# A perceiver layer on one core: sparse mask ahead of the last factors, key weights and context first in the opening, more dummy TensorE work in the tail

## The chip, the cores and the metric

The kernel runs on one core of one Trainium2 chip. Its metric is device time in microseconds (us). The engines are TensorE (PE; its weight loads are listed as PEld), VectorE (DVE), ScalarE (ACT), GpSimd (POOL) and SyncE (SP), which issues the transfers.

## What is computed

A latent x of 64 rows by 512 goes through cross attention over a context of 6272 rows (32 query heads, 8 key/value heads of 128, rotary positions on q and k), then a sparse mixing layer, then a hyper-connection layer with a Sinkhorn iteration. Cut to what matters:

```python
q, k, v = ln(x) @ wq, ctx @ wk, ctx @ wv               # 32 heads, 8 heads, 8 heads of 128
attn = softmax(rope(q) @ rope(k).T / sqrt(128) + mask)  # 64 x 6272 per head
x = x + (attn @ v) @ wo
mix = (w1 @ w2.T) * sparse_mask                         # 512 x 512
x = x + gelu(ln(x) @ mix + b2)
xn = ln(x); r = rms(xn)
logits = r @ [W_res, W_pre, W_post].T + bases           # 24 per row
H_res = sinkhorn(logits[:16] / 0.1, 50 iterations)      # 4 x 4 per row
x = x + H_res, H_pre, H_post applied to the 4 streams of xn
```

## The kernel before

Most products are split: a value is kept as a high part (rounded to fp32r) and a low part (what is left), and each product is three matmuls, high by high, high by low, low by high (`split_matmul`, L529). ScalarE makes the high parts (an activation with Copy), VectorE or GpSimd the low parts (a subtraction).

The context is worked in 7 blocks of 896 rows, 7 tiles of 128 each. A block has 4 units of two key/value heads, a unit has two slots, one for each head (h counts them from 0 to 55). In a slot TensorE computes two halves of scores, and fills the time with projections for the next unit and with the P.V product of the head before. VectorE adds the mask and keeps the running minimum, ScalarE takes the exponentials and writes two fp16 planes, which SP transposes with a transfer (`turn_probs`, L400). The rescaling factor of each head goes to DRAM as a row and comes back spread over all partitions (`row_of_factors` L408, `spread_factors` L414); VectorE reads that in `acc_scale` (L1184) one slot later. Every engine's order is written out by hand, and semaphores tie them together. SP's transfers form one queue in the order of the program.

Opening. SP (L426 to L446) loads x, the identity, weight stage 0 (the keys' weights of heads 0 and 1), context tiles 0 to 3, the rope tables, tiles 4 to 6, the query rope table, then stages 3, 1, 2, the attention mask, stages 4 to 8 and small tables. Stage 3k holds key or value weights, 3k+1 and 3k+2 query weights. ScalarE (L866 to L874) makes wk_hi (`w_hi(0)`), ct_hi of tiles 0 to 6, wv_hi (`w_hi(1)`), then parts of keys and queries. GpSimd (L1033 to L1040) makes wk_lo, rotates key pieces 0 and 1, makes wv_lo (`w_lo(1)`), rotates piece 2, the first query group, piece 3, the second group. VectorE (L1213 to L1224) splits context tiles 0 to 3, copies xnT, splits tiles 4 to 6, and makes the rope products. TensorE (L683 to L695) transposes xn, projects key pieces 0 to 2, query group 0, key piece 3, query group 1, and enters the slots; the first slot begins with scores (which need qt_lo) and the first value projection (which needs wv_lo, L558).

Last block. SP (L490 to L526) issues, after each head's planes and its row of factors, the spread of the factors and then one load of the tail's weights: parts 0 and 1 of wo, w1, w2t, and in slot h = 6 the sparse mask (L514). Slot 7 begins with parts 2 and 3 of wo (L494 to L496). In slot 7 TensorE computes w1 by w2t in four pieces (`pe_mix`, L666), and VectorE multiplies each by the mask (L1260, `fill`), between its other steps: piece 0 comes before the masking of the second half of the scores. Then l_inv, the low part of wo part 2, piece 2, `acc_scale` of h = 54, and the normalising of acc follow on VectorE.

Tail. TensorE projects out (L719, L720), does 20 dummy transposes (`keep_awake`, L678), transposes xn (L739), does 4 dummies, and multiplies by the mix in two halves (L748). VectorE and ScalarE make xf, TensorE transposes it and computes the logits (L756); about 55 us of Sinkhorn steps on VectorE and the output follow.

## Time and profile before

| | us |
|---|---|
| median of 3 runs | 1008.31 |
| lowest, highest | 1007.52, 1008.56 |
| the profiled execution | 1007.76 |
| its span, first to last instruction | 1005.6 |
| TensorE busy | 919.8 |
| VectorE busy | 731.8 |
| ScalarE busy | 614.0 |
| GpSimd busy | 333.2 |

A row of the timeline is: start, duration, engine, line, operation, out<-in with shapes and types, how many in a row; in brackets, the idle time of the engine before it and what ended that. "SPq" rows are transfers being issued; their duration is that of the issue. A row of the windows view has the stretch, its length, the busy time of each engine with the number of its instructions, then TensorE's granted clock (1.00 is full speed), the share of the 16 DMA engines and GB/s.

### The profile page before, as it was taken

The numbers are of one execution on the slowest core, as the hardware profiler recorded it, in microseconds if no ns is written. First come the engines' busy times: TensorE is split into PE (matmuls) and PEld (weight loads), VectorE is DVE, ScalarE is ACT, GpSimd is POOL, SyncE is SP. The second block draws the span as 40 slices with busy tenths as digits, with TensorE's granted clock in tenths as the row PEclk, the third lists the DMA queues.
The fourth block names the chain that finished last, engine by engine and source line by source line (L and its number), as shares of the span: only waits on it lengthen the run. The fifth ranks groups of instructions, "written<-read, shape, count | busy, mean of one in ns | idle before, by whom it ended". The sixth has DMA issues, their size and how long they took to land. (4 is left out here: it accounts for less than half of the span.)

```text
span 1005.6 us, 16998 instructions
## 1 busy us (share of the span) xinstructions
PE 919.8 (91%) x6009; PEld 851.0 (85%) x6009; DVE 731.8 (73%) x1463; ACT 614.0 (61%) x1002; POOL 333.2 (33%) x259
## 2 busy tenths in 40 slices
PE   5999999999999999999999999999999999988400
PEld 4999998999989999999999999999998998956300
DVE  6466668676787677777786777867778777756787
ACT  3366657666676677666686666766667667644200
POOL 3453552233443223443323443323344324500000
PEclk9999999999999999999999999999999999999655
DMA  9679648564545645555455655755654575692000
GB/s 280 143 124 183 128 85 170 96 108 82 115 80 102 117 68 111 100 108 99 79 104 101 106 96 87 114 96 101 88 114 79 116 155 91 80 267 83 0 0 6
DMA packets 272708, 107.13 MB, mean 107 GB/s; under 512 B 219248, under 2 KB 264048, under 8 KB 272624
## 3 DMA queue, kind: packets, MB, share of 16 engines
q1 hardware_dynamic: 272624, 106.06, 54.9%
q8 instruction: 47, 0.77, 0.3%
q14 instruction: 37, 0.30, 0.1%
HBM read 54.45 MB, written 0.19 MB: 54 GB/s over the span
## 5 line engine op out<-in xcount | busy, mean ns | idle before, releaser
L1021 POOL TENSOR_TENSOR rc<-rc,rs 128x512 f32<-128x512 f32 x112 | 133.8, 1194 | 338.0 <-DVE rs L1137 338.0
L531 PE MATMUL p_kv<-wv_hi,ct_hi 128*128 128x256 f32 x784 | 222.0, 283 | 0.0
L533 PE MATMUL p_kv<-wv_hi,ct_lo 128*128 128x256 f32 x784 | 222.0, 283 | 0.0
L532 PE MATMUL p_kv<-wv_lo,ct_hi 128*128 128x256 f32 x784 | 221.9, 283 | 0.0
L1025 POOL TENSOR_TENSOR kt_lo<-rc,kt_hi 128x512 fp32r<-128x512 f32 x112 | 159.7, 1426 | 164.2 <-ACT kt_hi L799 164.2
L1153 DVE SCALAR_TENSOR_TENSOR planes<-scores,planes 128x896 f16<-128x896 f32 x112 | 128.1, 1143 | 111.8 <-ACT planes L826 110.2
L531 PE MATMUL p_kv<-ct_hi,wk_hi 128*128 128x512 f32 x448 | 164.0, 366 | 6.4 <-DVE ct_lo L1105 6.2
L532 PE MATMUL p_kv<-ct_lo,wk_hi 128*128 128x512 f32 x448 | 163.4, 365 | 0.0
L533 PE MATMUL p_kv<-ct_hi,wk_lo 128*128 128x512 f32 x448 | 163.2, 364 | 0.0
L1169 DVE CUSTOM_DVE_ANT_0 scores<-p_s,mask_sb,n_run 128x896 f32<-128x896 f32 x112 | 128.4, 1146 | 41.1 <-PE p_s L533 38.9
L531 PEld LDWEIGHTS p_kv<-wv_hi,ct_hi 128*128 128x128 f32 x784 | 150.3, 192 | 0.0
L533 PEld LDWEIGHTS p_kv<-wv_hi,ct_lo 128*128 128x128 f32 x784 | 150.2, 192 | 0.0
L532 PEld LDWEIGHTS p_kv<-wv_lo,ct_hi 128*128 128x128 f32 x784 | 150.2, 192 | 0.0
L799 ACT ACTIVATE kt_hi<-rc 128x512 fp32r<-128x512 f32 x112 | 63.9, 571 | 122.0 <-POOL rc L1021 122.0
L819 ACT ACTIVATE scores<-scores,n_run 128x896 f32<-128x896 f32 x112 | 115.5, 1031 | 0.0
L531 PE MATMUL p_o<-pt_hi,v_hi 128*128 128x256 f32 x392 | 111.4, 284 | 1.2 <-ACT pt_hi L809 1.2
L533 PE MATMUL p_o<-pt_hi,v_lo 128*128 128x256 f32 x392 | 110.8, 283 | 0.0
L532 PE MATMUL p_o<-pt_lo,v_hi 128*128 128x256 f32 x392 | 110.7, 282 | 0.0
L1135 DVE TENSOR_TENSOR rc<-p_kv,cos_sb 128x512 f32<-128x512 f32 x112 | 69.3, 619 | 56.2 <-POOL kt_lo L1025 28.5
L826 ACT ACTIVATE planes<-scores 128x896 f16<-128x896 f32 x112 | 106.5, 951 | 3.5
L809 ACT ACTIVATE pt_hi<-turned 128x896 fp32r<-128x896 f16 x112 | 105.5, 942 | 1.5 <-DMA turned<-planes 1.5
L809 ACT ACTIVATE pt_lo<-turned 128x896 fp32r<-128x896 f16 x112 | 105.4, 941 | 0.0
(181 smaller groups left out, 1690.8 us busy)
## 6 DMA issues: line engine op xcount, KB each, us to landing
ctx_raw<-in_ctxT SPq DMA_DIRECT2D x49, 256.0 KB, 6.8
stage<-in_wq SPq DMA_DIRECT2D x16, 512.0 KB, 6.8
fac_all<-fac_row SPq DMA_DIRECT2D x55, 128.0 KB, 4.6
turned<-planes SPq DMA_TRANSPOSE x224, 3.0
cos_sb<-in_cosT SPq DMA_DIRECT2D x7, 448.0 KB, 4.0
sin_sb<-in_sinT SPq DMA_DIRECT2D x7, 448.0 KB, 4.7
mask_sb<-in_mask SPq DMA_DIRECT2D x14, 224.0 KB, 3.8
stage<-in_wk SPq DMA_DIRECT2D x4, 512.0 KB, 5.2
```

Source lines behind the costliest of these rows:

```text
L531: nc.tensor.matmul(out, w_hi, x_hi, start=start, stop=False)
L532: nc.tensor.matmul(out, w_hi, x_lo, start=False, stop=False)
L533: return nc.tensor.matmul(out, w_lo, x_hi, start=False, stop=stop)
L799: nc.scalar.activation(kt_hi[:, i // 2, f], rc[:, f], ACT.Copy).then_inc(k_hi_ready, 1)
L809: nc.scalar.activation(dst[:, :, q], turned[:, i, plane, :, :], ACT.Copy, scale=1.0 / LIFT).then_inc(ready, 1)
L819: nc.scalar.activation(scores[:, i, :], scores[:, i, :], ACT.Exp, bias=n_run[:, b % 2, c], scale=-1.0, accum_out=rsum[:, c]).then_inc(prob ...
L826: nc.scalar.activation(planes[:, i, 0, :], scores[:, i, :], ACT.Copy, scale=LIFT).then_inc(plane_hi_ready, 1)
L1021: nc.gpsimd.tensor_tensor(rc[:, f], rc[:, f], rs[:, f], ALU.add).then_inc(k_rotated, 1)
L1025: nc.gpsimd.tensor_tensor(kt_lo[:, i // 2, f], rc[:, f], kt_hi[:, i // 2, f].bitcast(F32), ALU.subtract).then_inc(k_lo_ready, 1)
L1135: nc.vector.tensor_tensor(rc[:, f], src[:, 0:n], cos_sb[:, f], ALU.mult)
L1153: nc.vector.scalar_tensor_tensor(out=planes[:, i, 1, :], in0=scores[:, i, :], scalar=LIFT, in1=planes[:, i, 0, :], op0=ALU.mult, op1=ALU.s ...
L1169: nc.vector.tensor_tensor_reduce(out=scores[:, i, :], in0=p_s[:, :, :].rearrange("p f n -> p (f n)")[:, 0:BK], in1=mask_sb[:, :], scale=-1 ...
```

## The change

It has three parts.

In the last block SP issues the spread of the factors after the load of the tail's weights instead of before it; in slot h = 6 the spread moves behind the sparse mask and, into the next slot, behind wo parts 2 and 3.

In the opening ScalarE issues context tiles 0 to 3, and SP tiles 4 to 6, rope, stages 1 and 2, the query table, stages 3, 4, 5, the mask, stages 6 to 8. The key weights of head 0 are split before those of head 1, with semaphores of their own. The first two key pieces use a new order of matmuls (`pe_project_first`): all high by high, then low weights by high context, then high weights by low context, each with its own wait. `w_hi(1)` and `w_lo(1)` move behind the first query group on ScalarE and GpSimd. VectorE copies xnT ahead of all context tiles. Twelve dummy transposes come before the first projection.

In the tail the 20 dummies become 36, and 28 new ones follow the product with the mix.

```diff
+        def load_ctx(queue, b, t):
+            need(queue, ctx_hi_ready, KT * (b - 1) + t + 1)
+            need(queue, ctx_lo_ready, KT * (b - 1) + t + 1)
+            queue.dma_start(ctx_raw[:, t, :, :], ...).then_inc(ctx_loaded[t], 16)
...
             load_stage(0)
-            load_ctx(0, 0)
-            load_ctx(0, 1)
-            load_ctx(0, 2)
-            load_ctx(0, 3)
+            for t in range(4, KT):
+                load_ctx(sp, 0, t)
             load_rope(0)
-            for t in range(4, KT):
-                load_ctx(0, t)
+            load_stage(1)
+            load_stage(2)
             sp.dma_start(qtab[:, :, :], A["qrope"]).then_inc(qtab_loaded, 16)
             load_stage(3)
-            load_stage(1)
-            load_stage(2)
+            load_stage(4)
+            load_stage(5)
             load_mask(0)
-            for n in range(4, 9):
+            for n in range(6, 9):
                 load_stage(n)
...
                     load_wo(2)
                     load_wo(3)
+                    spread_factors(HKV * NB - 2)
...
                 if h < HKV - 1:
                     row_of_factors(HKV * (NB - 1) + h)
-                    spread_factors(HKV * (NB - 1) + h)
                 if h < 2:
                     load_wo(h)
...
                 elif h == 6:
                     sp.wait_ge(k_projected, 16 * NB)
                     sp.dma_start(smask_sb, ...).then_inc(smask_loaded, 16)
+                if h < HKV - 2:
+                    spread_factors(HKV * (NB - 1) + h)
...
+        def pe_project_first(pe, i):
+            tiles = (i + 1) * KT // 2 + 1 - i
+            cols = key_piece(i)
+            out = p_kv[i][:, 0:cols.stop - cols.start]
+            pe.wait_ge(w_first_hi, 1)
+            pe.wait_ge(ctx_hi_ready, tiles)
+            for c in range(DC):
+                nc.tensor.matmul(out, wk_hi[:, c, 0:DH], ct_hi[:, c, cols], start=(c == 0), stop=False)
+            pe.wait_ge(w_first_lo, 1)
+            for c in range(DC):
+                nc.tensor.matmul(out, wk_lo[:, c, 0:DH], ct_hi[:, c, cols], start=False, stop=False)
+            pe.wait_ge(ctx_lo_ready, tiles)
+            for c in range(DC):
+                last = nc.tensor.matmul(out, wk_hi[:, c, 0:DH], ct_lo[:, c, cols], start=False, stop=(c == DC - 1))
+            last.then_inc(k_projected, 1)
...
-            if i == 0 and isinstance(b, int) and b == 0:
+            if i == (2 if g == 0 else 0) and b == 0:
                 pe.wait_ge(w_lo_ready, 2 * g + 1)
...
+            keep_awake(12)
             for i in range(3):
                 pe_project_k(pe, 0, 0, i)
...
             project_out(18, HQ).then_inc(pe_step, 1)
-            keep_awake(20)
+            keep_awake(36)
...
                 last.then_inc(pe_step, 1)
+            keep_awake(28)
             pe.wait_ge(dve_step, DVE_XF)
...
-            w_hi(0)
-            for t in range(KT):
+            for t in range(4):
+                load_ctx(act, 0, t)
+            act.wait_ge(stage_loaded[0], 16)
+            nc.scalar.activation(wk_hi[:, :, 0:DH], stage[0][:, :, 0:DH], ACT.Copy).then_inc(w_first_hi, 1)
+            for t in range(4):
                 ctx_hi(0, t)
+            nc.scalar.activation(wk_hi[:, :, DH:SC], stage[0][:, :, DH:SC], ACT.Copy).then_inc(w_hi_ready, 1)
+            for t in range(4, KT):
+                ctx_hi(0, t)
+            act_k_hi(act, 0, 0, 0)
+            act_k_hi(act, 0, 0, 1)
+            act_k_hi(act, 0, 0, 2)
+            q_hi(0)
             w_hi(1)
-            for i in range(3):
-                act_k_hi(act, 0, 0, i)
-            q_hi(0)
             act_k_hi(act, 0, 0, 3)
             q_hi(1)
...
-            w_lo(0)
+            pool.wait_ge(stage_loaded[0], 16)
+            pool.wait_ge(w_first_hi, 1)
+            nc.gpsimd.tensor_tensor(wk_lo[:, :, 0:DH], ...).then_inc(w_first_lo, 1)
+            pool.wait_ge(w_hi_ready, 1)
+            nc.gpsimd.tensor_tensor(wk_lo[:, :, DH:SC], ...).then_inc(w_lo_ready, 1)
             rotate(0, 0, 0)
             rotate(0, 0, 1)
-            w_lo(1)
             rotate(0, 0, 2)
             rotate_q(0)
+            w_lo(1)
             rotate(0, 0, 3)
             rotate_q(1)
...
-            for t in range(4):
-                ctx_lo(0, t)
             dve.wait_ge(pe_step, PE_XNT)
             step(nc.vector.tensor_copy(xnT[:, :, :].rearrange("p c n -> p (c n)"), p_o[:, 0:DC * TOK]), DVE_XNT)
-            for t in range(4, KT):
+            for t in range(KT):
                 ctx_lo(0, t)
```

## Rows read from the trace of the kernel before

**Rows 1.** The page, part 1: busy time, share and instructions of TensorE.
```profile
PE 919.8 (91%) x6009; PEld 851.0 (85%) x6009; DVE 731.8 (73%) x1463; ACT 614.0 (61%) x1002; POOL 333.2 (33%) x259
```

**Rows 2.** The timeline, 0 to 36 us, of ScalarE, TensorE and GpSimd.
```profile
6.25 1.06 ACT L855 ACTIVATE wk_hi<-stage 128x1024 fp32r<-128x1024 f32 x1 [4.23 <-DMA stage<-in_wk]
...
9.83 0.63 ACT L860 ACTIVATE ct_hi<-ctx_raw 128x512 fp32r<-128x512 f32 x1 [0.25 <-DMA ctx_raw<-in_ctxT]
...
12.25 0.76 PE L531 MATMUL p_kv<-ct_hi,wk_hi 128*128 128x512 f32 x1 [5.39 <-DVE ct_lo L1105]
...
24.85 2.39 POOL L1003 TENSOR_TENSOR wv_lo<-stage,wv_hi 128x1024 fp32r<-128x1024 f32 x1
...
31.82 0.72 POOL L1013 TENSOR_TENSOR qt_lo<-rq,qt_hi 128x256 fp32r<-128x256 f32 x1 [0.59 <-ACT qt_hi L864]
...
32.59 0.79 PE L531 MATMUL p_s<-kt_hi,qt_hi 128*128 128x512 f32 x1 [1.93 <-POOL qt_lo L1013]
...
35.00 0.41 PE L531 MATMUL p_kv<-wv_hi,ct_hi 128*128 128x256 f32 x1
```

**Rows 3.** The windows view, four stretches of the opening.
```profile
12.25:15.30 3.05, 3.05 (x7) 2.45 (x8) 1.62 (x3) 1.72 (x3) 0.00 (x0) 1.00 1.17 306
15.30:21.30 6.00, 6.00 (x30) 5.26 (x29) 4.43 (x7) 1.86 (x3) 1.64 (x2) 1.00 1.09 301
28.90:32.30 3.40, 1.76 (x16) 1.62 (x15) 0.00 (x0) 0.65 (x2) 2.43 (x3) 1.00 0.34 41
32.60:35.00 2.40, 2.40 (x7) 2.11 (x7) 1.27 (x3) 0.52 (x1) 1.70 (x2) 0.50 0.00 0
```

**Rows 4.** The timeline, 875 to 912 us, of SP, VectorE, TensorE and ScalarE.
```profile
875.90 1.04 SPq L412 DMA_DIRECT2D fac_row<-fac  x1
880.21 0.32 SPq L417 DMA_DIRECT2D fac_all<-fac_row  x1
880.58 0.43 SPq L514 DMA_DIRECT2D wk_f_hi<-in_smask  x1
...
883.15 9.20 SPq L406 DMA_TRANSPOSE turned<-planes  x1
...
889.22 0.69 DVE L1260 TENSOR_TENSOR wk_f_lo<-p_kv,wk_f_hi 128x512 f32<-128x512 f32 x1 [10.13 <-DMA wk_f_hi<-in_smask]
...
895.23 1.36 PE L662 MATMUL p_s<-ident,l_inv 128*128 128x128 f32 x8 [3.66 <-DVE l_inv L1290]
...
898.27 0.42 DVE L1193 TENSOR_TENSOR acc<-acc,fac_all 128x256 f32<-128x256 f32 x1
...
911.24 1.90 ACT L838 ACTIVATE wo_hi_wk<-wo_rope 128x2048 fp32r<-128x2048 f32 x1
```

**Rows 5.** Transfers by line (KB, median us to landing); windows view, 885 to 895.
```profile
fac_all<-fac_row SPq DMA_DIRECT2D x55, 128.0 KB, 4.6
...
wk_f_hi<-in_smask SPq DMA_DIRECT2D x1, 1024.0 KB, 8.5
...
wo_rope<-in_wo SPq DMA_DIRECT2D x1, 1024.0 KB, 5.9
...
885.00:895.00 10.00, 6.58 (x31) 4.16 (x29) 4.88 (x9) 3.83 (x5) 0.00 (x0) 1.00 1.05 375
```

**Rows 6.** The timeline of TensorE, 921 to 939 us; windows view, 926.6 to 930.
```profile
921.84 2.34 PE L681 MATMUL p_s<-ident 128*128 128x128 f32 x20
...
927.47 3.19 PE L748 MATMUL p_o<-wk_f_lo,xnT 128*64 128x256 f32 x8
930.49 1.89 PE L748 MATMUL p_kv<-wk_f_lo,xnT 128*64 128x256 f32 x8
936.27 0.46 PE L739 MATMUL p_f<-ident,xf 64*128 64x64 f32 x4 [3.88 <-DVE xf L1099]
937.33 1.05 PE L756 MATMUL p_o<-wf_sb,xnT 128*64 128x24 f32 x8 [0.60 <-DVE mv L1363]
...
926.60:930.00 3.40, 3.40 (x10) 1.96 (x11) 0.42 (x1) 0.00 (x0) 0.00 (x0) 0.50 0.00 0
```

More of the change, by code:

```diff
@@ L288, in perceiver @@
         acc_lo_ready = sem("acc_lo_ready")
+        w_first_hi = sem("w_first_hi")
+        w_first_lo = sem("w_first_lo")
         w_hi_ready = sem("w_hi_ready")
@@ L366, in perceiver @@
         block = ctx.enter_context(nc.Block())
+        def load_ctx(queue, b, t):
+            need(queue, ctx_hi_ready, KT * (b - 1) + t + 1)
+            need(queue, ctx_lo_ready, KT * (b - 1) + t + 1)
+            queue.dma_start(ctx_raw[:, t, :, :],
+                         A["ctxT"][:, bass.ds(b * BK + t * P, P)].rearrange("(c p) n -> p c n", p=P)
+                         ).then_inc(ctx_loaded[t], 16)
         @block.sync
@@ L390, in load_rope @@
                 sp.dma_start(sin_sb[:, :], A["sinT"][:, bass.ds(b * BK, BK)]).then_inc(rope_loaded, 16)
-            def load_ctx(b, t):
-                need(sp, ctx_hi_ready, KT * (b - 1) + t + 1)
-                need(sp, ctx_lo_ready, KT * (b - 1) + t + 1)
-                sp.dma_start(ctx_raw[:, t, :, :],
-                             A["ctxT"][:, bass.ds(b * BK + t * P, P)].rearrange("(c p) n -> p c n", p=P)
-                             ).then_inc(ctx_loaded[t], 16)
             def turn_probs(h, i):
@@ L464, in _ @@
                     for t in range(KT):
-                        load_ctx(1, t)
+                        load_ctx(sp, 1, t)
             def sp_block(b):
@@ L477, in sp_block @@
                     for t in range(2 * h, min(2 * h + 2, KT)):
-                        load_ctx(b + 1, t)
+                        load_ctx(sp, b + 1, t)
                     spread_factors(HKV * b + h)
@@ L539, in pe_project_k @@
             need(pe, v_lo_ready, 4 * (u - 1) + i + 1)
+            if i < 2 and (b, g) == (0, 0):
+                pe_project_first(pe, i)
+                return
             if i < 2 and g == 0:
@@ L1032, in _ @@
             nc.gpsimd.tensor_tensor(mv[:, 2:3], mv[:, 1:2], mv[:, 3:4], ALU.pow).then_inc(pool_step, 1)
-            w_lo(0)
+            pool.wait_ge(stage_loaded[0], 16)
+            pool.wait_ge(w_first_hi, 1)
+            nc.gpsimd.tensor_tensor(wk_lo[:, :, 0:DH], stage[0][:, :, 0:DH], wk_hi[:, :, 0:DH].bitcast(F32), ALU.subtract
+                                    ).then_inc(w_first_lo, 1)
+            pool.wait_ge(w_hi_ready, 1)
+            nc.gpsimd.tensor_tensor(wk_lo[:, :, DH:SC], stage[0][:, :, DH:SC], wk_hi[:, :, DH:SC].bitcast(F32), ALU.subtract
+                                    ).then_inc(w_lo_ready, 1)
             rotate(0, 0, 0)
             rotate(0, 0, 1)
-            w_lo(1)
             rotate(0, 0, 2)
             rotate_q(0)
+            w_lo(1)
             rotate(0, 0, 3)
```

## Prediction, on record before the changed kernel was run

> **What bounds the kernel now.** I read the page's busy shares first: TensorE works 91% of the span [rows 1]. Then I listed the places where TensorE stands still, because elsewhere an earlier operand buys nothing. From the first scores at 32.59 us to the end of the last full P.V product near 891.6 us it pauses only for about 4 us in all, and none of those pauses (0.9 us at a block's new context, 1.2 us for probabilities, 0.2 us per block) is touched by the change. So the middle is a solid body of TensorE work. Time can come only from how early that body begins, and from the tail behind it.
>
> In the opening the reader sees three things. TensorE waits 5.39 us for the low part of the context before its first key projection at 12.25 us [rows 2]. It waits again 1.93 us for qt_lo before the first scores [rows 2]. And it runs at half clock twice: 7 matmuls of 512 columns take 3.05 us before 15.3 us, against 30 mixed ones in 6.0 us behind it, and the granted clock is 0.50 over the first scores, after a stretch in which TensorE was busy 1.76 of 3.40 us [rows 3].
>
> In the tail VectorE waits 10.13 us for the sparse mask, whose transfer is issued at 880.58 us, right behind the spread of the factors at 880.21 [rows 4]. The second half of the last head's scores stands behind that wait on VectorE, then the exponentials, the sums, l_inv (for which TensorE waits 3.66 us) and the whole chain to acc at 898.27 us [rows 4].
>
> **Part 1, the mask ahead of the last factors.** SP is free at 875.90 + 1.04 = 876.94 us, and what the mask waits for (the last key projection) is long done. It is now issued 3.6 us sooner. It also gets out from behind the spread. The spread takes 4.6 us to land (median) and the mask 8.5 us [rows 5]. The queue moves 375 GB/s once the plain loads run [rows 5], so 1.05 MB is 2.8 us; with about 2 us from issue to first data (the 64 KB identity, issued at 1.39, landed at 3.56), the mask lands near 882.0 instead of 889.1. By then the first product that it masks is ready (TensorE ends it near 881), and so is the second half of the scores (882.2). Masking the product (0.69 us) ends at 882.7, where it ended at 889.9: 7.2 us sooner. TensorE has its own work until 891.6 and then goes straight on to the inverses, so its 3.66 us wait is gone too.
>
> What is late next is the spread itself. It is now issued behind mask, wo part 2 and wo part 3: 1.05 + 1.05 + 1.84 = 3.93 MB, at 375 GB/s 10.5 us. From a first byte at 879 that is 889.5, and the spread then needs its own 2.5 to 4.5 us (4.6 median less the 2 us before data, and the longest of the trace, whose landing took 6.2). It lands between 892 and 894; I take 893. VectorE would be ready to scale acc at 891.3 (the third mix product leaves TensorE at 890.5). So acc is scaled at 893.0 instead of 898.27, and the mask's 7.2 us shrink to 5.3. The moved spread costs SP itself nothing, but the transposes behind it are held: one issue stood 9.20 us on SP because the queue was full [rows 4], and it cannot clear before the spread has drained. I put the transfers behind it 3.1 us earlier than now. ScalarE takes wo_rope at 911.24 [rows 4], 1.5 us after it landed (903.88 + 5.9) [rows 5]; 3.1 + 1.5 = 4.6, and 1 us of slack behind that gives 5.0 rather than 5.3. **Part 1: -5.0 us**; between -7.0 (spread lands by 891.3) and -3.0 (it lands at 894 and the last wo parts are 1 us later still). In the other slots of the last block the spread moves behind 0.8 to 1.05 MB, 2.8 us of transfer that fits into the wait for its row; nothing reads it for 5 us. Zero, with that slack as cover.
>
> **Part 2, the opening.** The context tiles 0 to 3 move from SP's queue to ScalarE's, and the first head's keys are split first (half of a 1.06 us activation [rows 2]).
> (a) ScalarE ended context tile 3 at 9.83 + 0.63 = 10.46 us, just after it landed [rows 2]. The new first projection asks only for high parts to begin, the low parts being used last. TensorE can begin near 10.5 to 10.8 instead of 12.25. But four context transfers now run beside the key weights, so these may land up to 1 us later than their 6.2 us. I take -1.5, ends 0 and -2.2.
> (b) The 12 dummy transposes run in the idle 6.86 to 12.25. If they bring the clock up before the projection, up to 1.4 us of the 3.05 us stretch comes back; if not, nothing. I take -0.7.
> (c) GpSimd's wv_lo subtraction (2.39 us [rows 2]) leaves the chain ahead of qt_lo. That chain ended at 31.82 + 0.72 = 32.54 [rows 2]; without it 30.15, before TensorE's own end of the second query projection (32.59 - 1.93 = 30.66). The whole 1.93 us wait goes. Ends -1.9 and -1.0.
> (d) With no wait there, the half clock over the first scores goes: 2.41 us from 32.59 to 35.00 become 1.2, and 0.4 us of the next product: -1.6, ends -1.6 and 0.
> (e) The new wait: wv_lo is now made after qt_lo, and the first value projection (35.00 [rows 2]) asks for it. The scores cover 1.2 us; 2.39 + 0.2 less 1.2 leaves +1.4, ends +1.0 and +2.6.
> **Part 2: -1.5 - 0.7 - 1.9 - 1.6 + 1.4 = -4.3 us.** GpSimd, ScalarE and VectorE are next needed by TensorE more than 10 us later (key weights of the second pair), so the shift is carried through. The mask and the rope tables land up to 3 us later and are read after that. The pauses in the middle move along unchanged.
>
> **Part 3, dummies in the tail.** 20 dummies take 2.34 us, then TensorE idles until 926.1; behind it the clock is 0.50 for 3.4 us. The first 8 products of the mix take 3.19 us, the second 8, at full clock, 1.89 [rows 6]. 36 dummies take 36 x 0.109 = 3.9 us from 921.84 and end just before xn arrives 4.2 us after that start. If the clock holds, the first eight cost 1.7 as well, and the four dummies before them end 0.3 earlier: -1.6. The 28 new dummies start when the mix ends and take 3.1 us at full clock; the wait for xf there is 3.88 us [rows 6], so they are hidden by 0.8. The eight small products that took 1.05 us [rows 6] at half clock would take 0.6: -0.4. **Part 3: -2.0 us**, ends 0 (below that in a rival) and -2.1.
>
> The trace does not show whether such dummies count as activity: here 2.34 us of them followed by 1.92 us idle ended in half clock, which fits both answers. The Trainium skill, "TensorE: Matmul & The Clock Gate", section "Part 4: PE-mode transpose", speaks against this part: a transpose "doesn't count as PE-busy the same way", and the full clock does not engage for it. By that rule part 3 would be 0 or a loss; it is the first rival.
>
> On (a), the rows of the opening show one queue filling the engines (each 256 KB tile landed 0.9 us after the last). The Trainium skill, "DMA: Bandwidth & Descriptors", section "Issuing engines are not separate DMA queues", says transfers of several issuers share the same 16 engines and save only issue time. By it ScalarE's queue gains no bandwidth, and (a) would be -1.5 as taken, not the -2.2 of its better end.
>
> **Sum.** -5.0 - 4.3 - 2.0 = -11.3 us. The profiled execution took 1007.76 us (span 1005.6, 2.2 around it), so 996.5; the median before is 0.55 above the profiled one, so the forecast is 997.0.
>
> **Rivals.**
> Dummy transposes don't hold the clock: part 3 gives 0, (b) gives 0: 997.0 + 2.0 + 0.7 = 999.7. If the fall also comes before the mix ends, the 28 dummies run at half clock, 6.0 us against a wait of 3.9, and the end moves 2 us further, 1001.7. For it: the half clock behind the 20 of today. Against: 1.92 us of plain idle stood there as well. Chance 0.30.
> The opening's wait moves instead of going: key weights land 1 us late and the wait of (e) is long enough to bring half clock over the first value projections, as 1.93 us did before the first scores. +1.0 (a), +1.2 (e), +1.6 (clock): 1000.8. For it: 1.4 us is near the 1.93 that did it. Against: a 1.2 us pause near 836 us left the clock at full. Chance 0.12.
> Slower than before: the spread, queued behind 3.93 MB, holds the acc chain. Its place is the acc scaling of head 54, its price what the landing is behind 893. From a landing of 898.3 part 1 turns into a loss, and from 904.5 it outweighs parts 2 and 3; landing at 907 gives 1011. Its packets are slow (up to 6.2 us for 128 KB), which is for it; needing 15 us more than the longest of the trace is against. Chance 0.02; that it lands between 895 and 900 (part 1 near -1, total 1001) 0.06.
> The forecast has 0.50.
>
> **How the numbers follow.** The best ends give -7.0, -6.1 and -2.1, which will not all meet; two of three near their ends give -13.5, so 994. The rivals at 999.7 to 1001.7 belong inside, so the range is 994.0 to 1002.0. It leaves out about 0.2. Faster by over 0.2% (2 us, about what a measurement can tell from no change) holds for all but the slow rival and a combination of misfortunes: 0.96; within 0.2%: 0.02; slower 0.02.
>
> **What would show it.** The wait for in_smask on VectorE near zero, and the mask landing about 5 us after its issue. TensorE's wait for l_inv gone, and acc scaled about 17 us after the last row of factors (before 22.4). The first key projection near 10.6, wv_lo as the releaser of the first value projection near 30.7. The granted clock at 1.0 from the last output projection to xf, and both halves of the mix alike. The prediction is wrong if the spread lands over 15 us after its issue, if half clock stands over the mix, or if the first value projection begins after 33.

## The result and the profile after

| | before, us | after, us |
|---|---|---|
| median | 1008.32 (4 runs) | 1001.91 (4 runs, 1001.28 to 1002.13) |
| the profiled execution | 1007.76 | 1001.77 |
| its span | 1005.6 | 999.9 |
| TensorE busy | 919.8 | 924.4 |

The ratio is 0.9937, with a 95% interval of 0.992 to 0.9954: 6.4 us faster, where 11.3 was forecast. The forecast was 997.0 in a range of 994.0 to 1002.0, so the time lies 0.1 us inside the upper end, and the working has to be gone through term by term.

To split the gain, the two traces are set side by side at four landmarks that both kernels have. The differences between neighbouring columns are the parts.

| | first key product of block 1 | acc scaled by the last factors | xn of the tail on TensorE | xf on TensorE | span |
|---|---|---|---|---|---|
| before | 159.50 | 898.27 | 926.11 | 936.27 | 1005.6 |
| after | 158.26 | 892.99 | 922.43 | 931.03 | 999.9 |
| difference | -1.24 | -5.28 | -3.68 | -5.24 | -5.6 (unrounded) |

So the opening gave 1.2 us (4.3 forecast), the mask 4.0 by the scaling of acc and only 2.4 by xn (5.0 forecast), and the dummies 2.0 (1.56 up to xf, 0.4 over the logits; 2.0 forecast).

The opening after the change: the timeline of ScalarE, TensorE and GpSimd, 0 to 36 us, which answers [rows 2].

```profile
0.74 2.10 ACTq L375 DMA_DIRECT2D ctx_raw<-in_ctxT  x4
10.07 0.63 ACT L893 ACTIVATE wk_hi<-stage 128x512 fp32r<-128x512 f32 x1 [5.92 <-DMA stage<-in_wk]
10.60 2.17 ACT L884 ACTIVATE ct_hi<-ctx_raw 128x512 fp32r<-128x512 f32 x4
...
8.23 0.66 PE L709 MATMUL p_o<-ident,xn 64*128 64x64 f32 x4 [8.23 <-DVE xn L1136]
8.82 2.82 PE L703 MATMUL p_s<-ident 128*128 128x128 f32 x12
12.92 2.05 PE L545 MATMUL p_kv<-ct_hi,wk_hi 128*128 128x512 f32 x4 [1.28 <-ACT ct_hi L884]
...
16.47 1.23 PE L551 MATMUL p_kv<-ct_lo,wk_hi 128*128 128x512 f32 x4
...
30.55 0.73 POOL L1044 TENSOR_TENSOR qt_lo<-rq,qt_hi 128x256 fp32r<-128x256 f32 x1 [0.59 <-ACT qt_hi L888]
31.50 2.38 POOL L1034 TENSOR_TENSOR wv_lo<-stage,wv_hi 128x1024 fp32r<-128x1024 f32 x1 [0.22 <-ACT wv_hi L879]
...
31.55 0.48 PE L533 MATMUL p_s<-kt_hi,qt_hi 128*128 128x512 f32 x1
...
34.02 0.35 PE L533 MATMUL p_kv<-wv_hi,ct_hi 128*128 128x256 f32 x1 [1.00 <-POOL wv_lo L1034]
```

ScalarE makes the key weights' high part at 10.07, having waited 5.92 us for their transfer; before it did so at 6.25 [rows 2]. The context tiles' high parts, which used to be made as the tiles landed, now stand behind it. TensorE's first projection therefore starts later than before (12.92 against 12.25), and the 12 dummies end 1.28 us ahead of it. At the other end the wait for qt_lo is gone, as forecast, and the new wait for wv_lo is 1.00 us.

The windows view, to be read with [rows 3] (stretch, length, busy time of the engines, granted clock, DMA share, GB/s): the first projection, the one behind it, the first scores with the wait for wv_lo, the stretch behind the wait for the context factors, and the mix.

```profile
12.90:16.80 3.90, 3.88 (x9) 3.13 (x10) 3.90 (x6) 1.96 (x4) 1.63 (x1) 1.00 1.09 355
16.80:19.70 2.90, 2.90 (x17) 2.73 (x17) 2.49 (x4) 0.00 (x0) 0.00 (x0) 1.00 1.10 345
31.50:34.00 2.50, 1.52 (x9) 1.07 (x8) 2.10 (x4) 0.00 (x0) 2.50 (x2) 1.00 0.00 0
...
904.20:907.70 3.50, 3.50 (x10) 2.69 (x9) 3.30 (x1) 3.50 (x4) 0.00 (x0) 0.51 0.48 175
923.50:927.10 3.60, 3.60 (x17) 2.11 (x17) 0.42 (x1) 0.42 (x1) 0.00 (x0) 1.00 0.02 5
```

One caution: ahead of the clock's first change in a trace the column shows 1.00 whatever the clock is. There the durations are the witness: 12 dummies took 2.82 us, 235 ns each, against 4.09 / 36 = 114 ns in the tail, and the first 4 matmuls of 512 columns took 2.05 us, where the last 4 of the same piece took 1.23. TensorE ran at 1.2 GHz until 16.8 us, and at 2.4 GHz behind it. Over the first scores it was at full speed, where before it was at half [rows 3].

The mask: the timeline of SP, VectorE and TensorE, 874 to 903 us, which answers [rows 4].

```profile
874.89 0.53 SPq L414 DMA_DIRECT2D fac_row<-fac  x1
875.47 0.44 SPq L514 DMA_DIRECT2D wk_f_hi<-in_smask  x1
...
878.36 3.89 SPq L419 DMA_DIRECT2D fac_all<-fac_row  x1
882.35 8.36 SPq L408 DMA_TRANSPOSE turned<-planes  x2
...
883.94 0.69 DVE L1295 TENSOR_TENSOR wk_f_lo<-p_kv,wk_f_hi 128x512 f32<-128x512 f32 x1 [6.20 <-DMA wk_f_hi<-in_smask]
...
890.06 1.03 PE L684 MATMUL p_s<-ident,l_inv 128*128 128x128 f32 x8
890.93 3.60 PE L694 MATMUL p_kv<-wk_f_lo,wk_f_hi 128*128 128x512 f32 x8
...
892.27 0.68 DVE L1295 TENSOR_TENSOR wk_f_lo<-p_kv,wk_f_hi 128x512 f32<-128x512 f32 x1
892.99 0.43 DVE L1230 TENSOR_TENSOR acc<-acc,fac_all 128x256 f32<-128x256 f32 x1
...
899.03 3.89 DVE L1264 TENSOR_TENSOR wo_ct_lo<-wo_ct,wo_hi_ct 128x3584 fp32r<-128x3584 f32 x1 [0.90 <-ACT wo_hi_ct L862]
...
902.98 0.50 PE L742 MATMUL p_kv<-wo_hi_ct,acc 128*128 128x512 f32 x1 [2.09 <-DVE wo_ct_lo L1264]
```

The mask is issued at 875.47, 5.1 us sooner than before [rows 4], and lands 8.4 us later, in the time it had needed before [rows 5]. VectorE's wait for it shrank from 10.13 to 6.20 us and didn't go.

Transfers by line, 874 to 892 us (KB, us to landing), which answers [rows 5].

```profile
wo_ct<-in_wo SPq DMA_DIRECT2D x1, 1792.0 KB, 14.8
...
wk_f_hi<-in_smask SPq DMA_DIRECT2D x1, 1024.0 KB, 8.4
wo_wv<-in_wo SPq DMA_DIRECT2D x1, 1024.0 KB, 10.6
fac_all<-fac_row SPq DMA_DIRECT2D x1, 128.0 KB, 13.3
```

The spread landed at 878.36 + 13.3 = 891.7, 0.3 us ahead of the forecast window of 892 to 894, and was not what acc waited for: VectorE had the third mix product to mask until 892.95. From VectorE's first mask product to acc both kernels take the same 9.05 us (889.22 to 898.27, 883.94 to 892.99), so acc moved by what the mask's landing moved.

The last three lines of the timeline above hold what was not foreseen. From acc to the product with the context factors both kernels take the same 10 us (898.27 to 908.25 before, 892.99 to 902.98 after), because VectorE works through it with one pause of 0.90 us in both. TensorE stands idle for 2.09 us ahead of that product, where it was 0.70 us before. These are the rows of the kernel before, of TensorE's timeline.

```profile
896.39 5.05 PE L672 MATMUL p_kv<-wk_f_lo,wk_f_hi 128*128 128x512 f32 x8
...
908.25 0.50 PE L719 MATMUL p_kv<-wo_hi_ct,acc 128*128 128x512 f32 x1 [0.70 <-DVE wo_ct_lo L1229]
```

The idle time grew by 1.4 us because TensorE got through the work ahead of it faster. Before, it waited 3.66 us for l_inv, the clock fell to half behind that wait, from 895.90 to 899.31 us, and the mix product there took 5.05 us. After, there was no such wait, and the same product took 3.60 us. That half clock had cost nothing, because acc and the context factors waited for VectorE: from acc to xn on VectorE it is 27.24 us before, and 27.26 in the run with the mask order alone, which has no half clock in this stretch.

Behind the longer idle time the granted clock fell to 0.51 for 3.5 us (window 904.20 to 907.70). From this product to xn on TensorE it is 17.86 us before and 19.45 after: 1.6 us of the mask's gain went back as clock.

The tail: TensorE's timeline, which answers [rows 6].

```profile
918.17 4.09 PE L703 MATMUL p_s<-ident 128*128 128x128 f32 x36
922.43 0.46 PE L762 MATMUL p_f<-ident,xn 64*128 64x64 f32 x4 [0.17 <-DVE xn L1136]
...
923.48 1.94 PE L771 MATMUL p_o<-wk_f_lo,xnT 128*64 128x256 f32 x8
925.25 1.89 PE L771 MATMUL p_kv<-wk_f_lo,xnT 128*64 128x256 f32 x8
927.08 3.28 PE L703 MATMUL p_s<-ident 128*128 128x128 f32 x28
931.03 0.46 PE L762 MATMUL p_f<-ident,xf 64*128 64x64 f32 x4 [0.68 <-DVE xf L1136]
932.10 0.65 PE L780 MATMUL p_o<-wf_sb,xnT 128*64 128x24 f32 x8 [0.60 <-DVE mv L1398]
```

The first half of the mix takes 1.94 us instead of 3.19, the logits 0.65 instead of 1.05 [rows 6], all at full clock. The 28 dummies fit into the wait for xf and end 0.68 us ahead of it.

### The profile page after: what moved, and what is told of

Its sections match the earlier page's. It is cut to its first block and busy times, and to the rows that moved or that the text cites. A ratio compares the mean times of both kernels' runs of the same rounds, so it can differ in the third digit from the quotient of the medians.

```text
span 999.9 us, 17113 instructions
## 1 busy us (share of the span) xinstructions
PE 924.4 (92%) x6065; PEld 856.2 (86%) x6065; DVE 732.1 (73%) x1463; ACT 613.2 (61%) x1003; POOL 333.7 (33%) x260
## 3 DMA queue, kind: packets, MB, share of 16 engines
q10 hardware_dynamic: 2112, 1.05, 0.4%
## 5 line engine op out<-in xcount | busy, mean ns | idle before, releaser
L533 PE MATMUL p_kv<-ct_hi,wk_hi 128*128 128x384 f32 (+1 forms) x440 | 160.4, 365 | 1.0 <-DVE ct_lo L1142 0.9
L534 PE MATMUL p_kv<-ct_lo,wk_hi 128*128 128x384 f32 (+1 forms) x440 | 160.0, 364 | 0.0
L535 PE MATMUL p_kv<-ct_hi,wk_lo 128*128 128x384 f32 (+1 forms) x440 | 159.8, 363 | 0.0
```

Source lines behind the costliest of these rows:

```text
L533: nc.tensor.matmul(out, w_hi, x_hi, start=start, stop=False)
L534: nc.tensor.matmul(out, w_hi, x_lo, start=False, stop=False)
L535: return nc.tensor.matmul(out, w_lo, x_hi, start=False, stop=stop)
```

## The experiments

Twelve kernels ran in three groups, one group on each of three chips, 4 to 6 runs each and 11 for the dummies alone. One trace was kept of each. A median is compared only with that of the kernel before on the same chip in the same group: 1007.35 us in the first (16 runs), 1007.87 in the second (9), 1007.18 in the third (7).

| kernel | median | against before | ratio, 95% |
|---|---|---|---|
| before + mask order alone | 1004.11 | -3.2 | 0.9955 to 0.9979 |
| before + opening alone | 1003.84 | -3.5 | 0.9951 to 0.9978 |
| before + tail dummies alone | 1006.04 | -1.3 | 0.9976 to 0.9994 |
| after, context all on SP | 999.68 | -7.7 | 0.9911 to 0.9938 |
| after, once more | 1000.70 | -7.2 | 0.9913 to 0.9940 |
| after, mask one head sooner | 997.62 | -10.3 | 0.9882 to 0.9913 |
| after, mask ahead of the row write | 997.46 | -10.4 | 0.9880 to 0.9910 |
| after, dummies in the new gap | 999.54 | -8.3 | 0.9902 to 0.9929 |
| context on SP + mask ahead of the row write | 995.20 | -12.0 | 0.9861 to 0.9893 |
| context on SP + mask sooner + gap dummies | 997.30 | -9.9 | 0.9882 to 0.9915 |
| context on SP + mask ahead of the row write, without the added tail dummies | 996.26 | -10.9 | 0.9873 to 0.9906 |
| after without the 12 opening dummies | 1001.71 | -5.5 | 0.9929 to 0.9962 |

### The three parts, each alone

The mask order alone:

```diff
                     load_wo(3)
+                    spread_factors(HKV * NB - 2)
...
                     row_of_factors(HKV * (NB - 1) + h)
-                    spread_factors(HKV * (NB - 1) + h)
...
+                if h < HKV - 2:
+                    spread_factors(HKV * (NB - 1) + h)
```

> The kernel before with the SP order of the last block alone (sparse mask and wo parts ahead of the spreads). Theory A (read from the traces of before and after): the mask is issued about 5 us sooner but takes as long as before from issue to landing (8.4 us), because the first packets behind the write of the factors' row are slow whichever transfer they belong to; acc is scaled 3.9 us sooner, and 1.6 us of it is lost again where TensorE then waits about 2 us for wo_ct_lo and falls to half clock. Total -2.3 us against before (about 1006.0), or -3.9 (1004.4) in an execution in which the clock doesn't fall. Rival (the prediction): the mask lands 5 us after its issue, -5.0 us, 1003.3.

The opening alone (the diff of the change without the mask order above and the dummies below):

> The kernel before with the new opening alone. Theory A: the key weights land near 10 us instead of 6.2, because context tiles on ScalarE's queue share the engines with them; the first value projection begins 1.0 us sooner and the half clock over it is gone: -1.3 us (1007.0). Rival (the prediction): -4.3 us (1004.0).

The dummies alone:

```diff
-            keep_awake(20)
+            keep_awake(36)
...
+            keep_awake(28)
             pe.wait_ge(dve_step, DVE_XF)
```

> The kernel before with 36 instead of 20 dummies and 28 new ones, nothing else. Theory A: the clock holds over the mix, -2.0 us (1006.3). Rival: dummies don't count as activity, 0 to +2 us (1008.3 to 1010), with a granted clock of 0.5 somewhere between xn and xf.

Measured: -3.2, -3.5 and -1.3 us, -8.0 in sum, where the whole change gave -6.4 in the first measurement and -7.2 in the second. All three help, and within the intervals (0.9 to 1.4 us each side) they add up. All medians are below the forecasts of 5.0, 4.3 and 2.0; only for the mask is the difference clear of the interval. With the mask order alone the mask is issued at 876.43 and lands at 884.28, 7.9 us later, and TensorE waits as it does in the kernel after:

```profile
884.37 0.69 DVE L1262 TENSOR_TENSOR wk_f_lo<-p_kv,wk_f_hi 128x512 f32<-128x512 f32 x1 [6.26 <-DMA wk_f_hi<-in_smask]
...
903.42 0.50 PE L721 MATMUL p_kv<-wo_hi_ct,acc 128*128 128x512 f32 x1 [2.13 <-DVE wo_ct_lo L1231]
```

So the 6.2 us of wait belongs to this part. The new gap is not its alone: with the opening alone, where VectorE still waits 8.67 us for the mask, TensorE's timeline has it too.

```profile
904.66 0.50 PE L740 MATMUL p_kv<-wo_hi_ct,acc 128*128 128x512 f32 x1 [2.11 <-DVE wo_ct_lo L1261]
```

What the gap goes with is the clock ahead of it. It is 2.1 us in both traces of single parts in which TensorE ran at full clock from the inverses on, 0.70 us in the kernel before, with one stretch of 3.4 us at half clock there, and with the dummies alone, where the half clock lasted 6.8 us (893.97 to 900.80), there is no pause at all ahead of that product.

With the mask order alone the clock stayed up behind the gap, and fell only at 922.17, over the mix; with the opening alone it did the same and fell at 923.87. A gap of 2.1 us does not bring half clock every time.

The opening alone missed its expectation of -1.3 us and came nearer to its rival's -4.3. In its trace the landmark at block 1 is 2.0 us ahead of the kernel before, acc 3.6 us. The 1.6 us between them arose in the last block: the row of factors landed 3.2 us after its issue instead of 4.3, and the mask 8.2 instead of 8.5. Whether that is the opening's doing or differs from run to run, one trace cannot tell.

### The opening: context tiles back in SP's queue

```diff
             load_stage(0)
-            for t in range(4, KT):
+            for t in range(KT):
                 load_ctx(sp, 0, t)
...
-            for t in range(4):
-                load_ctx(act, 0, t)
             act.wait_ge(stage_loaded[0], 16)
```

> The changed kernel with context tiles 0 to 3 back on SP's queue, right behind the key weights. Theory A (two queues at once hold the key weights back): the key weights land near 6.3 us, the first projection begins near 10.6 instead of 12.9, the first value projection near 31.5 to 32 instead of 34.0; -2.2 us against the changed kernel (999.7). Rival (the total of bytes is the limit, not the order): the context tiles land as late as before the swap and nothing moves by more than 0.5 us (1001.9).

Measured: 999.68 us, 7.7 under before. In the traces the span is 2.8 us less than that of the kernel after, but the medians show only 0.5 to 1.3 us more gain than for the kernel after (7.2 and 6.4), with intervals that overlap; 2.2 was expected. TensorE's and ScalarE's timelines, 5 to 11 and 28 to 32 us:

```profile
5.81 0.63 ACT L891 ACTIVATE wk_hi<-stage 128x512 fp32r<-128x512 f32 x1 [3.79 <-DMA stage<-in_wk]
...
10.61 1.17 PE L545 MATMUL p_kv<-ct_hi,wk_hi 128*128 128x512 f32 x4 [0.96 <-ACT ct_hi L884]
...
28.45 0.50 PE L533 MATMUL p_s<-kt_hi,qt_hi 128*128 128x512 f32 x1 [0.68 <-POOL qt_lo L1042]
...
31.14 0.36 PE L533 MATMUL p_kv<-wv_hi,ct_hi 128*128 128x256 f32 x1 [1.22 <-POOL wv_lo L1032]
```

The key weights are split at 5.81 instead of 10.07, and the first projection starts at 10.61, where the prediction had put it. Moving the four context tiles to the second queue was the fault: in the kernel after x landed at 5.42 and the key weights at 10.04, here at 3.42 and 5.79, with the same transfers in the same sizes. The move made two changes at once. The tiles went out on a queue of their own, and they went out sooner (issued from 0.74 us on, the key weights at 1.99; on SP from 2.47 on, behind them). No run tells the two apart. The gaps at 28.45 and 31.14 show the next bound, GpSimd's qt_lo and wv_lo.

The profiled executions allow one more reading, at the landmark "first key product of block 1". It was 159.50, 158.56 and 160.16 in three traces with the opening of before; 158.26, 157.51, 158.41, 158.42, 158.46 and 156.92 in six with that of after; 155.39, 156.45, 156.56 and 156.03 in four with the context on SP. The means are 159.4, 158.0 and 156.1. Within a group the entries differ by up to 1.6 us. Part of that is the clock: with the context on SP it first rose at 10.0, 15.8, 10.5 and 15.0 us, in the same order, and in the trace of 156.56 it fell once more over the first value projections, as told below.

### The 12 opening dummies

```diff
-            keep_awake(12)
```

> The kernel after without the 12 dummy transposes ahead of the first projection. The prediction gave them 0.7 us of the opening, as they were to bring the clock up sooner. Theory from the trace of after: the dummies end at 11.64, the first projection starts at 12.92 whatever they do, and the clock rises at 16.78; without them it rises no more than 1 us later, and the first value projection moves by less than 0.5 us, so the time stays within 0.3 us of the kernel after. The rival: without them the clock rises 2.5 us or more later and the time is 0.7 us or more longer.

Measured: 1001.71 us, 5.5 under before, against 6.4 and 7.2 for the kernel after in the other groups. The medians speak for the dummies by 0.9 to 1.7 us, as the rival had it, but the intervals overlap, so the timing decides nothing. In the trace the projection starts at 12.21 (12.05 to 13.5 with them), the clock rises at 15.47 (with them between 15.9 and 17.2 in five traces, at 11.78 in a sixth), and the block 1 landmark is 157.29, inside the spread of the six. On the average no gain of theirs is shown, and none is excluded.

They can bring the clock up, though. In three of the ten traces with them it rose ahead of the first projection or within 0.2 us of its start, at 11.78, 10.0 and 10.5 us, when TensorE had done nothing but 4 transposes of xn and the 12 dummies. In the four traces without them it rose at 15.26 us at the soonest, 3.0 us or more into the projections. The trace with 11.78 has the lowest landmark of its six, 156.92, where the mean of the other five is 158.2.

### The mask: where in SP's queue

First the unchanged kernel after, as the control of this group:

> The changed kernel once more, as the neighbour of the next three on one chip. Expected 0.9937 of the kernel before, as measured; both theories give the same here.

Then the mask's load ahead of the transposes of slot 6, and in another kernel just ahead of that head's row write:

```diff
+                if h == HKV - 2:
+                    sp.wait_ge(k_projected, 16 * NB)
+                    sp.dma_start(smask_sb, ...).then_inc(smask_loaded, 16)
...
-                elif h == 6:
-                    sp.wait_ge(k_projected, 16 * NB)
-                    sp.dma_start(smask_sb, ...).then_inc(smask_loaded, 16)
```

> The changed kernel with the sparse mask issued one step sooner still, before the transposes of slot 6 and so not behind the write of a row of factors. Theory A (the slow first packets belong to the transfer behind the row's write): the mask lands 5 us or less after its issue and long before it is read; VectorE's wait for it (6.2 us in the changed kernel) goes. The second half of the scores is masked 3.8 us sooner, TensorE's work until 890 and the spread of the factors (landing near 892) then bound acc: it is scaled 0 to 1.5 us sooner, so 0 to -1.5 us against the changed kernel. Rival B (a load of 1 MB always takes 7.4 to 8.5 us here): it lands 8 us after its issue, the wait goes as well, the same gain. Rival C (the mask's wait is what still bounds the tail): -3.8 us.

```diff
+                if h == 6:
+                    sp.wait_ge(k_projected, 16 * NB)
+                    sp.dma_start(smask_sb, ...).then_inc(smask_loaded, 16)
                 if h < HKV - 1:
                     row_of_factors(HKV * (NB - 1) + h)
...
-                elif h == 6:
-                    sp.wait_ge(k_projected, 16 * NB)
-                    sp.dma_start(smask_sb, ...).then_inc(smask_loaded, 16)
```

> The changed kernel with the mask issued just ahead of the write of the row of factors instead of just behind it (0.6 us sooner, straight behind the transposes). Theory A (slow first packets behind the row's write): the mask lands 5 us after its issue, near 879.5, the wait for it is under 1 us. Rival B (any large load after an idle queue starts slowly, or the transposes cause it): it lands 8 us after its issue, near 882.9, and the wait is still over 5 us.

Measured: 1000.70 (the control), 997.62 and 997.46 us. Both are 3.1 to 3.2 us faster than the control. For the first that is more than the 0 to 1.5 us expected: the spread landed at 889.07 instead of near 892, acc was scaled 3.2 us sooner (890.20), and no half clock followed. Nor did its mask land within 5 us. It stood behind the spread of the head before and took 8.1 us, but it was issued at 862.05 and nobody waited for it. The second one is the informative one, because it issues the mask 0.2 us sooner only. Its timeline of SP and VectorE:

```profile
875.26 0.57 SPq L505 DMA_DIRECT2D wk_f_hi<-in_smask  x1
875.93 0.47 SPq L414 DMA_DIRECT2D fac_row<-fac  x1
...
882.81 0.34 SPq L419 DMA_DIRECT2D fac_all<-fac_row  x1
...
880.55 0.69 DVE L1295 TENSOR_TENSOR wk_f_lo<-p_kv,wk_f_hi 128x512 f32<-128x512 f32 x1 [2.50 <-DMA wk_f_hi<-in_smask]
890.61 0.42 DVE L1230 TENSOR_TENSOR acc<-acc,fac_all 128x256 f32<-128x256 f32 x1 [0.40 <-DMA fac_all<-fac_row]
```

And its transfers by line:

```profile
wk_f_hi<-in_smask SPq DMA_DIRECT2D x1, 1024.0 KB, 5.2
...
fac_all<-fac_row SPq DMA_DIRECT2D x1, 128.0 KB, 7.7
...
fac_row<-fac SPq DMA_DIRECT2D x1, 1.0 KB, 6.9
```

The mask lands 5.2 us after its issue instead of 8.4, the very figure that the prediction had assumed. What it had lost is a matter of its neighbour in the queue: right behind the row write it took 8.4, 7.9, 8.3, 8.3, 8.8 and 8.0 us in six traces, ahead of it 5.2, 5.9 and 5.8 in three. The trace's single packets say where: in the kernel after the mask's first 16 packets took 2.3 to 3.9 us each, and the later ones 84 ns; ahead of the row write its first 16 took 0.1 to 0.2 us each, although they began at nearly the same time (876.51, and 876.60 in the kernel after). In the kernel before it was the spread, next behind the row write there, whose first packets took 1.0 to 1.7 us each; in the kernel after, where it stands behind the weights, they took 0.05 us. Behind the spread, as in the kernel before, the mask was no faster: 8.1 to 8.5 us in five traces. In the kernel with the mask one head sooner it was wo_wv (issued at 875.43), and the queue moved next to nothing between the row write's last packet at 876.1 and 878.9. That the row write delays the mask behind it is shown, by the swap of the two alone; the spread and wo_wv in the mask's place fit it. Why (its 128 pieces of 8 bytes into DRAM are the suspect) is not shown. The delay does not vanish when the mask goes ahead, it falls on the transfers behind. The wait on VectorE fell by 3.7 us to 2.50, where under 1 us was expected, because the issue came 0.2 us sooner and not 0.6, and the landing at 880.46 and not 879.5. acc was scaled 2.8 us sooner (890.61 against 893.41 in the control), now held by the spread for 0.40 us. The gap ahead of the context factors' product is gone and with it the half clock.

### Dummies in the new gap

```diff
+                    if hq == WO_FIRST[3]:
+                        for _ in range(16):
+                            nc.tensor.transpose(p_kv[1][:, 0:P], ident[:, :], ident[:, :])
                     if hq == WO_FIRST[i]:
                         pe.wait_ge(wo_lo_ready[i], 1)
```

> The changed kernel with 16 dummy transposes more, where TensorE now waits 2.09 us for wo_ct_lo. Theory A (that wait throws the clock to half over the next 3.4 us and costs 1.6 us in such executions): the clock stays at full from the opening to the mix; -1.6 us where the fall was, the mean between -0.8 and -1.6 against the changed kernel. Rival (TensorE is not what bounds there, probabilities and wo parts are): no change within 0.3 us although the clock holds.

Measured: 999.54 us, 1.2 under the control, as expected, though the intervals overlap. In its trace the gap was 0.29 us and full clock followed; the control had a gap of 2.10 us and half clock behind it. In the traces the stretch from the scaling of acc to xn on VectorE is 28.88 us in the control and 27.31 here: 1.6 us, the same as the clock cost read from the two main traces.

### The versions put together

Context on SP and the mask ahead of the row write (the two diffs above together):

> The kernel after with two edits: all context tiles of the opening are issued from SP behind the key weights' stage, and the mask's load is issued just ahead of the last half's row write instead of behind it. If the two shortfalls are separate places that add up, this is the kernel after less 2.8 us of the opening (first value projection near 31.2 instead of 34.0, as the context-on-SP kernel showed) and less 3 to 4 us of the mask (wait for it 2.5 us or less, no TensorE gap ahead of the context factors' product, clock at full speed from the opening to behind the logits): about 10 us under the kernel before of the same chip (7.7 with the context on SP alone, plus some 3 more), a span near 993.3. The rival, that both change the same bound of SP's queue or that the earlier opening brings back the mask wait: 7.5 to 8.5 us under before.

Context on SP with the mask one head sooner and the 16 gap dummies:

> The kernel after with all context tiles of the opening on SP, the mask's load issued one head sooner still (ahead of the last head but one's slot, near 859), and 16 dummy transposes where TensorE had waited for the low half of the context factors. Theory that only the place behind the row write was wrong: no gain over the kernel that issues the mask just ahead of the row write, so about 10 us under before, with the 16 dummies costing their own 1.8 us or less where no gap is left for them to fill. The rival, that the mask is still late in that kernel (its wait was 2.5 us there and none here): 1 us or more faster than it.

The first of these two again, with the tail's dummies as before the change (the diff of the dummies alone, taken back):

> The kernel with the context on SP and the mask ahead of the row write, but with the dummy transposes of the tail as before the change (20 and none instead of 36 and 28). Theory that the added dummies are worth what the traces show: slower by 1.3 to 2.0 us than the same kernel with them, with half clock over the mix of the value halves (3.2 and 1.9 us instead of 1.9 and 1.9) and over the logits (1.05 instead of 0.65). The rival, that a shorter wait ahead of them leaves the clock up without them: no difference within 0.4 us, full clock over the mix.

Measured: 995.20, 997.30 and 996.26 us. The first is 12.0 us under before, the fastest of all, and more than either repair alone (7.7 and 10.4), where about 10 was expected. Against the 10.4 the intervals overlap a little; the traces have both steps, 2.0 us at the first value projection (32.20 for 34.21) and 2.1 us at acc (888.52 for 890.61), so the two repairs work at separate places. VectorE's wait for the mask is 3.3 us.

The second scales acc at 888.59, so sooner than ahead of the row write buys nothing; but it has xn 1.95 us later, and the dummies account for it. TensorE's timeline:

```profile
898.98 1.91 PE L739 MATMUL p_kv<-ident 128*128 128x128 f32 x16
```

They stand in no gap any more, so their whole length is paid. They were to cost "1.8 us or less", and the kernel is 2.1 us slower than the first by the medians, with intervals that just overlap. Its opening also shows what the second rival of the prediction described. It waited 0.69 us for qt_lo and 1.18 us for wv_lo, and then:

```profile
27.40:31.00 3.60, 1.73 (x8) 1.24 (x8) 2.43 (x5) 0.76 (x1) 3.39 (x3) 1.00 0.80 193
31.00:34.40 3.40, 3.40 (x17) 3.40 (x17) 0.00 (x0) 0.86 (x3) 2.33 (x3) 0.50 0.01 2
```

The kernel that differs only in the mask and those 16 dummies had a clock that rose 5.3 us later, got to the same point 1.4 us later, with one wait of 1.01 us, kept full clock, and was level at block 1 (156.45 and 156.56).

The third lost 1.1 us without the added dummies, with intervals that overlap. In its trace the mix ran at full clock all the same, behind the same 1.91 us of idle time that led to half clock in three other traces. From xn to xf on VectorE it is 10.16 us in the kernel before, 10.18 and 10.28 with the mask order and the opening alone, 8.59 in this trace. In all ten traces with the added dummies it is 8.6. So the dummies are an insurance: 1.6 us where the clock would have fallen, nothing where it would not, and 0.25 to 0.4 us over the logits, which took 0.65 us in all ten and 0.90 to 1.05 us in the four without them.

## Why the prediction was right or wrong

**Direction, size and range.** Faster, and in the range; 6.4 us instead of 11.3. That it is in the range is luck: it is 0.1 us from the end, and the range reached that far to take in rivals at 999.7 to 1001.7, none of which came true as it was described. (Its lower end was put at 994 where 1008.3 - 13.5 gives 994.8; nothing rests on that.) Of the three signs of being wrong that the prediction named, one came true: the first value projection began at 34.02, after 33. Of its signs of being right, the wait for the mask near zero (6.20), its landing in 5 us (8.4) and a first key projection near 10.6 (12.92) failed; those for l_inv, wv_lo and the tail's clock held, and acc came 18.1 us after the row of factors where about 17 was given.

**Part 1, the mask.** Right: the issue came 5.1 us sooner (3.6 forecast for the order, and the opening's 1.2), the wait for l_inv is gone, and the spread landed at 891.7, near the 892 to 894 that was given, 13.3 us behind its issue. Wrong: "with about 2 us from issue to first data". That start-up time was taken from the identity's load in an empty queue; behind the row write the first data needed 3 us more, and the mask 8.4 us in all. The wait for it was 6.2 us, not near zero, and acc gained 4.0 us, not 5.3. The mask's 8.5 us and the spread's longest 6.2 us stood in the rows, and the prediction put them down to the spread and not to what came before both. That acc was scaled at 892.99, where 893.0 was forecast, is luck: the forecast had the spread as the last to arrive and left out the opening's 1.2 us, and in the run the mask's landing still set it. "Costs SP itself nothing" was wrong too: the spread's issue stood 3.89 us on SP, 0.32 before. Missing: the step from acc to the tail. It was taken for granted that what moves at acc arrives in the tail. A half clock that had cost nothing went from behind l_inv, TensorE's gap ahead of the context factors grew to 2.09 us, and the half clock behind that gap cost 1.6 us. The part's lower end was -3.0; it came to -2.4.

**Part 2, the opening.** (a) was the term that failed: -1.5 forecast, +0.67 measured. The transfers of the second queue delayed the key weights by 3.8 us, where "up to 1 us" was allowed, and ScalarE works behind them in order. The Trainium skill, "DMA: Bandwidth & Descriptors", section "Issuing engines are not separate DMA queues", says that several issuers share the same engines; the trace agrees (both queues in flight, x 2.0 and the key weights 3.8 us later), and the mistake was to read it as no gain when it meant that the urgent transfer gets only a share. (b) -0.7 forecast: the dummies ran at half clock and the clock rose 1.5 us later than before; no gain is shown in this trace, and an early rise in three traces of ten. (c) came as said, -1.9. (d), -1.6, was -0.94 over the scores, which take 1.47 us at full clock and not 1.2, and some 0.3 over the next product. (e), +1.4, was 1.00. Up to the first value projection the trace has 0.89 (TensorE ready for the scores at 31.55 instead of 30.66) - 1.93 + 1.00 - 0.94 (scores at full clock, 1.47 instead of 2.41 us) = -0.98 us, 34.02 for 35.00, and -1.24 at block 1. With the context on SP the landmark is 3.3 us ahead of before by the means of four and three traces, near the 4.3 forecast: apart from (a) the mechanism was right, and the transfers of the second queue were in its way.

**Part 3, the dummies.** Forecast -2.0, trace -1.96: right, with a reservation that only the experiments gave. Timed alone it was 1.3 us, with an interval of 0.6 to 2.4. That the kernel before may not run the mix at half clock in every execution would explain it; one trace without the dummies (of a faster kernel) shows such a case, but no run counts them. The first rival is refuted: between 918.17 and 931.0 TensorE did 68 dummy transposes and 16 products at a granted clock of 1.00. The Trainium skill, "TensorE: Matmul & The Clock Gate", section "Part 4: PE-mode transpose", says that a transpose does not count as busy in the same way; the window 923.50 to 927.10 and the ten traces speak against it in this use, with 128 by 128 transposes of 4-byte values back to back, and so do the three early rises in the opening.

**Sum.** Opening 4.3 - 1.2 = 3.1 us short, mask 5.0 - 2.4 = 2.6 us short (1.0 at acc, 1.6 the clock), dummies as said: 5.7 us. That is the 11.3 less the 5.6 of the spans. The medians differ by 0.8 more than the spans: 0.4 of it lies outside the span in the two profiled executions, and 0.4 is what the profiled executions differ from their medians.

## What to carry to other kernels

Price a transfer's start from a transfer that stood at the same place in the queue, not from one in an empty queue. Keep urgent loads ahead of small writes to DRAM, and ahead of less urgent loads: with one queue in order of need the key weights landed 4 us sooner than with two in parallel. When a step moves forward, follow it to the end of the path: a half clock that cost nothing can hide an idle stretch, and where that stretch opens it can cost clock itself, here 1.6 us of 4. Dummy work pays only in a stretch that stays idle, and where the clock falls in some executions only, one trace per kernel is too little to price it.

## What the runs showed of the hardware

- What came next behind the 1 KB row write was slow to start. The 1 MB mask took 7.9 to 8.8 us right behind it (six traces) and 5.2 to 5.9 ahead of it (three), with first packets of 2.3 to 3.9 us each in the kernel after; the spread in its place in the kernel before had first packets of 1.0 to 1.7 us, against 0.05 us in the kernel after, where it stood further back, and a 1 MB part of wo moved next to nothing until 3.5 us after its issue.
- The key weights landed at 9.2 to 10.6 us in the seven traces with four context transfers on a second queue, issued from 0.74 us on, and at 5.5 to 6.2 us in the seven with them behind the key weights on SP.
- A transfer's issue took longer with much in the queue ahead of it: that of the 128 KB spread 0.32 us before, and 3.89 us behind 3.93 MB.
- Dummy transposes held 2.4 GHz over the tail in ten of ten traces, and in three of ten the clock rose in the opening ahead of the first projection or 0.2 us into it. The same idle gap of 1.91 us without them brought 1.2 GHz in three traces and not in a fourth, a gap of 2.1 us ahead of the context factors' product did so in four and not in two, and the first rise of the clock in one and the same opening lay anywhere from 10.0 to 15.8 us.
